# Three score banks in turn, and the probability turns in two groups, in the pair loop of a perceiver layer

## The edit

Scores take banks 4, 5 and 6 in turn, and each block waits for the bias of the block three before it. The turns go to banks 5, 6, 7, 6, and come as two groups of two after two value blocks each; the wait of the third is for the attention's result in bank 7 to be moved out. The wait for the four copies stands ahead of the attention's first matmul.

```diff
         Q_BANK = ((4, 5, 6, 7), (2, 3, 6, 7))
-        T_BANK = (5, 6, 5, 6)
+        S_BANK = (4, 5, 6, 4, 5, 6, 4, 5)
+        T_BANK = (5, 6, 7, 6)
...
                 if n == 0:
                     pe.wait_ge(kt_lo, 4 * p + 4)
                     pe.wait_ge(qbd_made, p + 1)
-                if n == 1 and not first:
-                    pe.wait_ge(pt_made, 4 * p - 1)
-                if not (first and n < 2):
-                    pe.wait_ge(s_biased, 8 * p + n - 1)
-                ins = mm3(bank[4 + n % 2][:, 0:SP_], lambda a: qbd[:, a, b, g, :],
+                if n == 2 and not first:
+                    pe.wait_ge(pt_made, 4 * p)
+                if n >= 3:
+                    pe.wait_ge(s_biased, 8 * p + n - 2)
+                ins = mm3(bank[S_BANK[n]][:, 0:SP_], lambda a: qbd[:, a, b, g, :],
                           lambda c: kT[:, c, g, b, :], True, True)
...
-            def probs_turn(p, n):
+            def probs_turn(p, n, first=False):
                 b, c = divmod(n, 2)
                 if c == 0:
                     pe.wait_ge(norm_done, 2 * p + b + 1)
-                if n >= 2:
-                    pe.wait_ge(pt_made, 4 * p + n - 1)
+                if n == 2 and not first:
+                    pe.wait_ge(o_moved, p)
+                if n == 3:
+                    pe.wait_ge(pt_made, 4 * p + 2)
...
                 pe.wait_ge(ptdiag_made, p + 1)
+                pe.wait_ge(pt_made, 4 * p + 4)
                 if not first:
                     pe.wait_ge(o_moved, p)
                 pe.matmul(bank[7][:, 2 * G * T:4 * G * T], blockmask[:], ptdiag[:].rearrange("p b g t -> p (b g t)"),
                           start=True, stop=True)
-                pe.wait_ge(pt_made, 4 * p + 4)
                 pe.wait_ge(v_made, 4 * p + 4)
...
-                if first:
-                    pe.wait_ge(q_made, 2 * G)
-                for i in range(4):
-                    values(q, i, 1 - par)
-                    probs_turn(p, i)
+                for b in range(2):
+                    values(q, 2 * b, 1 - par)
+                    values(q, 2 * b + 1, 1 - par)
+                    probs_turn(p, 2 * b, first)
+                    probs_turn(p, 2 * b + 1, first)
...
-                dve.tensor_tensor(Pn[:, b, g, 0:S], bank[4 + n % 2][:, 0:S], biasmask[:, b, g, :], ALU.add
+                dve.tensor_tensor(Pn[:, b, g, 0:S], bank[S_BANK[n]][:, 0:S], biasmask[:, b, g, :], ALU.add
                                   ).then_inc(s_biased, 1)
```

More of the change, by code:

```diff
@@ L552, in step @@
                     attend(p - 1, 1 - par, second)
+                if first:
+                    pe.wait_ge(q_made, 2 * G)
                 scores(p, 2, first)
```

## The computation

```python
def xattn(query, key, value, mask, Wq, bq, Wk, bk, Wv, bv, Wo, bo, rel_emb):   # 16 heads of 32
    q = heads(query @ Wq.T + bq); k = heads(key @ Wk.T + bk); v = heads(value @ Wv.T + bv)
    scores = einsum('bhtd,bhsd->bhts', q, k) * HEAD_DIM ** -0.5
    scores = where(mask, scores + relative_bias(rel_emb), -inf)
    out = einsum('bhts,bhsd->bhtd', softmax(scores), v)
    return merge(out) @ Wo.T + bo

x = x + xattn(layernorm(x), ctx, ctx, mask, ...)      # ctx: (32, 257, 512)
x = x + attn(layernorm(x), ...)
x = x + ffn(layernorm(x), ...)
```

## Baseline

| what | value |
|---|---|
| median of three runs | 799.33 us |
| the profiled execution: time / span of the profile | 799.51 / 797.8 us |
| TensorE matmuls (PE) busy | 752.7 us, 94% |
| TensorE weight loads (PEld, overlap PE) | 593.3 us, 74% |
| VectorE (DVE) / ScalarE (ACT) / GpSimd (POOL) busy | 63% / 41% / 45% |
| chain of work that ended last | PE 83%, DVE 11%, ACT 2% |
| mean granted TensorE clock | 0.992 of full speed |

### Its profile

The page is one execution under the profiler, slowest core; times in us unless marked ns, Lnnn a source line. Parts: engine busy times, 40 slices in busy tenths (PEclk is TensorE's granted clock), DMA queues, the critical chain, the costliest instruction groups (busy, mean ns, idle before and its releaser), DMA issues.

```text
span 797.8 us, 15899 instructions
## 1 busy us (share of the span) xinstructions
PE 752.7 (94%) x5873; PEld 593.3 (74%) x5873; DVE 501.7 (63%) x921; ACT 329.0 (41%) x642; POOL 356.7 (45%) x445
## 2 busy tenths in 40 slices
PE   6989999999999999999999999899897779999997
PEld 5768888888888888888888888646653347887885
DVE  5823574565566466456457556748599986657564
ACT  5424434334235244244343323402454465545452
POOL 3824674664665656557457455400699200000000
PEclk9989999999999999999999999999999999999999
DMA  8321212012021111201201131200020013444442
GB/s 322 127 105 62 79 58 87 30 57 85 30 84 58 52 63 56 85 30 56 85 30 56 33 150 44 93 1 1 1 81 1 1 48 106 152 141 136 154 127 113
DMA packets 18099, 61.40 MB, mean 77 GB/s; under 512 B 2192, under 2 KB 4880, under 8 KB 15120
## 3 DMA queue, kind: packets, MB, share of 16 engines
q1 hardware_dynamic: 18064, 60.90, 22.3%
HBM read 58.80 MB, written 2.10 MB: 76 GB/s over the span
## 4 chain that ended last, share of the span: by engine, by line
PE 83%; DVE 11%; ACT 2%; issue 2%; DMA 1%; DVEq 0%; SPq 0%; ACTq 0%
PE bank L484 69%; PE bank L696 3%; PE bank L523 3%; PE bank L540 2%; DVE Pn L1161 1%; DVE p L1344 1%; PE bank L531 1%; DVE hqsq L1308 1%; DVE dq L1306 1%; DVE xres L1091 1%; DVE s L1342 1%; DVE m L1335 1%; DMA ctxs<-in_ctx 1%; DVE lg L1332 1%; DVE r L1072 1%
## 5 line engine op out<-in xcount | busy, mean ns | idle before, releaser
L484 PE MATMUL bank<-ctxT,wkT 128*128 128x512 f32 x768 | 187.9, 394 | 8.0 <-DVE ctxT L1115 7.6
L484 PE MATMUL bank<-wvT,ctxT 128*128 128x512 f32 x768 | 189.5, 396 | 0.0
L484 PEld LDWEIGHTS bank<-ctxT,wkT 128*128 128x128 f32 x768 | 141.1, 189 | 35.9 <-issue 8.3
L484 PEld LDWEIGHTS bank<-wvT,ctxT 128*128 128x128 f32 x768 | 140.8, 188 | 27.6
L393 POOL TENSOR_TENSOR ctxT<-ctxs,ctxT 128x2048 fp32r<-128x2048 f32 x15 | 69.0, 4603 | 98.2 <-ACT ctxT L858 98.2
L484 PE MATMUL bank<-xn3T,wT 128*128 128x512 f32 x384 | 93.8, 397 | 3.2 <-issue 3.2
L854 ACT COPY V<-bank 128x512 f32<-128x512 f32 x64 | 37.6, 587 | 134.2 <-PE bank L484 133.9
L1178 DVE COPY PT<-bank 128x512 f32<-128x512 f32 x64 | 43.8, 687 | 77.3 <-PE bank L523 77.3
L484 PEld LDWEIGHTS bank<-xn3T,wT 128*128 128x128 f32 x384 | 73.0, 191 | 20.4 <-issue 4.0
L917 ACT ACTIVATE Pn<-Pn,nmax 128x257 f32<-128x257 f32 x128 | 63.7, 499 | 51.5 <-DVE nmax L1166 51.5
L1161 DVE TENSOR_TENSOR Pn<-bank,biasmask 128x257 f32<-128x257 f32 x128 | 49.7, 420 | 53.0 <-PE bank L484 53.0
(11 more groups left out here) (152 smaller groups left out, 1015.9 us busy)
## 6 DMA issues: line engine op xcount, KB each, us to landing
ctxs<-in_ctx SPq DMA_DIRECT2D x15, 1024.0 KB, 4.8
w_int<-in_ffn_w SPq DMA_DIRECT2D x24, 512.0 KB, 3.6
w_scan<-in_ffn_w SPq DMA_DIRECT2D x16, 576.0 KB, 3.7
w_int<-in_ffn_w SPq DMA_DIRECT2D x24, 256.0 KB, 2.6
xres<-in_x_bt SPq DMA_DIRECT2D x2, 1024.0 KB, 11.0
xres<-in_x_tb SPq DMA_DIRECT2D x1, 2048.0 KB, 7.7
out<-xres SPq DMA_DIRECT2D x4, 512.0 KB, 3.1
masku<-in_mask SPq DMA_DIRECT2D x16, 64.2 KB, 4.3
```

The costliest lines, as they stand in the source:

```text
L484: ins = pe.matmul(dst, lhs(a), rhs(b), start=first and n == 0, stop=last and n == len(passes) - 1)
```

## Expected

The prediction took TensorE to bound the pair loop. Taking 5 us for the score wait and 3 us for the turns off 799.3 us gave 791.3 us; it predicted 791.5 us, range 788.5 to 795.5 us.

## On the chip

Faster: a run takes 1.0% less time than it did.

The changed kernel takes 791.95 us, the median of five runs (791.6 to 792.72), against 800.98 us for the kernel before (five runs, 798.84 to 801.36): a ratio of 0.990 with a 95% interval of 0.9882 to 0.9917. The 799.33 us from which the forecast subtracts is the median of three of these five runs. The forecast was 791.5 us.

What follows compares the result with a forecast made beforehand.

Steps and rivals of the forecast that it cites:

- TensorE bounds the loop: Pair loop: TensorE matmuls busy 26.43 of 26.60 us a turn, VectorE 17.11; gains where TensorE stalls arrive almost whole.
- The score wait, 5 us: Seventh score block waits for its bank, 0.37 us; 14 waits total 5.9 us; three banks take off 5 us.
- the longest wait: The 1.0 us score wait, where VectorE's own pace sets the time; the change does not make VectorE faster.
- The grouping, 3 us: Turns: two of four passages go, 0.13 us each, 0.26 us a turn, 3.9 us in 15 turns, counted as 3.
- The late copy of 0.69 us: One more VectorE copy ahead of the next pair's biases, hidden in 2.83 us idle; exposed in full, 10.4 us more.
- The sum: Whole kernel: 799.3 - 5 - 3 = 791.3 us, from the score wait and the turns.

## Looking back

### Why the prediction was right, and which of its terms was not

**The main cause: TensorE no longer waits for VectorE to empty a score bank.** Each turn of the pair loop had, among its eight score blocks, three in a row on two PSUM banks, and the third had to wait until the bias of the first was added. A third bank lets it wait for a block that was finished long before. With the three banks alone the kernel took 794.69 us, against 799.98 us before, and a turn of the loop, from the start of one attention to the next, took 28.50 us instead of 28.92 us. With three banks and the old wait put back, it took 799.66 us and the weight loads stood 0.37 us idle in every turn again.

**TensorE bounds the loop: right, but the turn was misread.** The forecast said that a gain reaches the end almost whole where TensorE stands still, and the loop shows it. But it called a window of 26.60 us one turn; by the starts of the attention a turn is 28.92 us. The window ended inside the last value block and left out the last turn of the probabilities. Nothing in the sum hung on that number. Of TensorE's matmuls the window showed only 0.17 us idle; the weight loads showed 0.37 us, and with the banks alone the turn became 0.42 us shorter. The Trainium skill, page "Perfetto Trace Analysis", section "Identifying the Most-Contended Engine", says that the busy share of matmuls is not a good measure of how near a kernel is to its peak rate, because pipelined matmuls look smaller in the trace, and names the busy share of weight loads as one to use instead. For these stalls the trace agrees: in the 14 waits for the bias between 150 and 545 us the matmuls showed 3.0 us and the weight loads 5.9 us.

**The score wait, 5 us: right in kind, a little too small.** The forecast took 5 us off for the wait of the third block of the group. In 13 turns the banks alone bring 375.93 - 370.49 = 5.44 us; with the turns grouped, the wait put back costs 374.94 - 369.38 = 5.56 us. The forecast counted nothing for the longest wait, since VectorE's pace sets the time there. That was nearly right: in the last pair the waits of 1.04 and 0.37 us became one of 0.69 us, but the weight loads then stood 1.85 instead of 1.40 us ahead of matmuls that need another result of VectorE. On the gap itself, the same page of the Trainium skill, "Perfetto Trace Analysis", section "Optimization Strategy", says that a gap which repeats on the engine that should be saturated can mean too few buffers. The trace agrees: the 0.37 us gap came in each turn and a third bank closed it; a third bank with the old wait did not.

**The grouping, 3 us: mis-sized threefold, and the step that failed.** The change puts the four turns into two groups of two. The forecast took a lone turn of four transposes at 0.56 us, a quarter of sixteen in a row at 0.43 us, and called the difference of 0.13 us the cost of a passage to transposes and back. Two passages fewer were to bring 0.26 us a turn. With the grouping alone a turn took 28.84 us, 0.08 us less, and the kernel 799.83 us against 799.98 us. In the traces two turns together do take 0.99 us where two lone ones took 2 x 0.56 us, so the 0.13 us is there. But a value block that follows a turn takes 2.63 us to the next start, and one that follows another projection block 2.72 us (a pair of them 5.44 us). Before, three of the four value blocks followed a turn, now one does, and 2 x 0.09 us go back. The price of a passage has to be taken over the whole stretch, four blocks and four turns: 12.85 us before, 12.78 us after.

**The late copy of 0.69 us: hidden in the loop, as forecast.** VectorE still idles 2.67 us ahead of the keys where it idled 2.83 us, and no wait of TensorE for it shows in the loop. It shows only behind the loop, where no key block stands ahead of the attention: the weight loads stand 0.44 us right behind the wait for those copies; with the turns one by one, and so one late copy, it was 0.29 us. And the forecast had no term for the wait itself, which the change moves ahead of the attention's first matmul. In the last attention that matmul's weights used to be loaded while VectorE still copied. With the grouping alone the attention's other matmuls start there 0.70 us after the last copy, and 0.06 us before the change.

**The sum: right by some luck.** The terms of 5 and 3 us made 8. The loop gives 6.55 us and what follows it, up to the output projection, 0.41 us more: 7.0 us together, and the same in two profiles of the changed kernel. So one term was a little too small, the other some 2 us too large, and the errors partly cancel. The first comparison of the medians shows 9.0 us (800.98 to 791.95 us), and its two profiles lie 7.9 us apart. In these the feed-forward block adds 2.0 us, most of it because TensorE ran at half clock for some 3 us in the profile before and not in the one after, and the first attention comes 1.05 us later in the profile after, which takes off. Neither repeats: when the changed kernel was run again it had that dip as well, its first attention came 0.83 us earlier than in the kernel before, and the ratio of the times was 0.9916.

### What to carry to other kernels

Count the blocks that go through a ring of buffers back to back, not the average rate: in this loop two banks were enough for every group of two and one too few for the group of three. Read such a gap off the weight loads, and price it by the distance between the starts of the same two blocks in successive turns. When a regrouping is priced, measure the whole stretch from start to start, since what one block saves the next may give back.

### What the runs showed that was not expected

- The same kernel ran the first 24 matmuls of its feed-forward block in 5.74 us at full clock and in 7.38 us at half clock. TensorE had been idle 2.79 us ahead of them in the first case and 2.77 us in the second, so the length of that gap alone does not decide. The kernel before had the dip after 3.15 us, that with three banks alone after 2.85 us, that with the grouping alone after 3.17 us, and that with the old wait after 2.97 us. The Trainium skill, page "TensorE: Matmul & The Clock Gate", section "What's actually happening", says that the number of slow matmuls at a kernel's start varies between runs of one kernel. Here the slow stretch lies late in the kernel, and the two profiles of one kernel differ in the same way, with 1.6 us between them.
- The start of the loop moves by 1.9 us between two executions of one kernel (the first attention at 98.93 and at 100.81 us), while 13 turns repeat within 0.01 us (369.37 and 369.38 us). For a change inside the loop the turn is the sharper measure by far.
- A value block's weight loads are 0.09 us shorter from start to start behind a turn of transposes than behind another projection block. What makes that difference was not tried.
